# A dense stage rebuilt around the tensor engine, with eight expert tiles placed among its last steps

## What was changed

1. Residuals. `xbo` (x + bo) is multiplied by the identity into the PSUM bank to which the projection is then added; for the second residual `x1T` times the identity is added to the feed-forward result in its bank. `beta1 + b2` is folded into `x1T`, and a correction of `b1` is computed once. The two additions on VectorE and the product and sum that GpSimd made (`x1b`) are gone.
2. Normalisations 1 and 2 are applied by ScalarE out of PSUM, with scale and shift; VectorE computes the moments, the scale and the shift, and two passes over a chunk for g2 and the outer residual.
3. The attention of all four chunks comes early; buffers hold four chunks instead of two. Banks are assigned anew.
4. The steps of expert tiles 0 to 7 are entries of the three order lists, among the steps of chunks 2 and 3. Tiles 0 to 3 use one bank for each product where the loop uses two. The buffers of the tile loop lie on top of `qT` and `xbo`.
5. Of the `keep_warm` calls before the loop, 6, 22, 6 and 3 products are gone and 2 and 4 are added; the 16 after the loop stay.

```diff
 PE_ORDER = [
-    ("attend", 0), ("attend", 1), ("turn", 0), ("project", 0), ("turn", 1), ("project", 1),
...
-    ("gate_turn", 2), ("gate", 2), ("route", 2), ("gate_turn", 3), ("gate", 3), ("route", 3)]
+    ("residual", 0), ("attend", 0), ("attend", 1), ("turn", 0), ("residual", 1), ("project", 0), ("attend", 2),
+    ("turn", 1), ("attend", 3), ("turn", 2), ("project", 1), ("norm1_turn", 0), ("residual", 2), ("up0", 0),
+    ("up1", 0), ("project", 2), ("up2", 0), ("up3", 0), ("turn", 3), ("norm1_turn", 1), ("down", 0), ("up0", 1),
+    ("up1", 1), ("up2", 1), ("norm1_turn", 2), ("up3", 1), ("residual", 3), ("project", 3), ("down", 1),
+    ("gate_turn", 0), ("up0", 2), ("gate", 0), ("up1", 2), ("up2", 2), ("route", 0), ("up3", 2),
+    ("norm1_turn", 3), ("down", 2), ("gate_turn", 1), ("up0", 3), ("gate", 1), ("up1", 3), ("up2", 3),
+    ("route", 1), ("count", 0), ("up3", 3), ("down", 3), ("gate_turn", 2), ("gate", 2), ("route", 2),
+    ("rows", 0), ("first", 0), ("second", 0), ("gate_turn", 3), ("rows", 1), ("hidden", 0), ("gate", 3),
+    ("first", 1), ("rows", 2), ("second", 1), ("third", 0), ("first", 2), ("second", 2), ("rows", 3),
+    ("hidden", 1), ("route", 3), ("third", 1), ("rows", 4), ("first", 3), ("second", 3), ("rows", 5),
+    ("first", 4), ("hidden", 2), ("rows", 6), ("first", 5), ("hidden", 3), ("second", 4), ("second", 5),
+    ("third", 2), ("rows", 7), ("first", 6), ("hidden", 4), ("third", 3), ("first", 7), ("third", 4),
+    ("hidden", 5), ("second", 6), ("second", 7), ("hidden", 6), ("third", 5), ("rows", 8)]
...
+SINGLE = 4
...
+        def single(i):
+            return i < SINGLE or (i - SINGLE) % 2 == 1
         def a_bank(i):
-            return bank[3 + i % 2]
+            return bank[0 if single(i) else 5]
         def b_bank(i):
-            return bank[5 + i % 2]
+            return bank[1 if single(i) else 6]
...
+                elif stage == "norm1":
+                    act.wait_ge(s["scale1_ready"], c + 1)
+                    for j in range(TC):
+                        ins = nc.scalar.activation(xn1[:, c, j * D:(j + 1) * D], r1(c, j), ACT.Identity,
+                                                   bias=shift[:, 0, c, j:j + 1], scale=rstd[:, 0, c, j:j + 1])
...
+                elif stage == "norm2":
+                        ins = nc.scalar.activation(u3[:, c * TC + j, :], r2(j), ACT.Identity,
+                                                   bias=shift[:, 1, c, j:j + 1], scale=rstd[:, 1, c, j:j + 1])
...
+                if stage == "residual":
...
+                    nc.tensor.matmul(projected(c)[:, :], ident, chunk(xbo, c), start=True, stop=False)
...
+                elif stage == "down":
...
                     for j in range(TC):
+                        nc.tensor.matmul(r2(j), x1T[:, c, j * P:(j + 1) * P], ident, start=True, stop=False)
                         for f in range(FC):
...
                 elif stage == "gate_turn":
-                    if c == CH - 1:
-                        keep_warm(5, 22)
...
-                    nc.vector.tensor_tensor(tiles(r1[:, b, :]), tiles(projected(c)[:, :]), chunk(xbo, c),
-                                            ALU.add).then_inc(s["r1_ready"], 1)
...
-                    nc.vector.tensor_tensor(r2, bank[7][:, :], x1b[:, b, :], ALU.add).then_inc(s["r2_ready"], 1)
...
+                    link(nc.vector.tensor_tensor(chunk(u3, c), chunk(u3, c), over_tiles(g2_b[:, :]), ALU.mult))
+                    nc.vector.tensor_tensor(chunk(u3, c), chunk(u3, c), chunk(x[:, :, 0:D], c),
+                                            ALU.add).then_inc(s["u3_ready"], 1)
...
-            for i in range(TILES):
+            for i in range(UNROLL, TILES):
```

More of the change, by code:

```diff
@@ L41 @@
 EARLY_CHUNKS = 2
-CNT = 256
 C_ID, C_MASK, C_HEAD, C_TRI, C_ONES = 0, P, 2 * P, 2 * P + HEADS, 3 * P + HEADS
@@ new lines @@
+DVE_ORDER = [
+    ("queries", 3), ("attend", 0), ("low", 0), ("attend", 1), ("moments1", 0), ("attend", 2), ("scale1", 0),
+    ("attend", 3), ("moments1", 1), ("low", 1), ("scale1", 1), ("low", 2), ("moments1", 2), ("low", 3),
[4 rows of a table added]
+    ("gate", 2), ("residual", 3), ("moments3", 3), ("prefix", 2), ("scale3", 3), ("route", 2), ("rows", 0),
+    ("gated", 0), ("rows", 1), ("gate", 3), ("prefix", 3), ("rows", 2), ("gated", 1), ("result", 0),
+    ("gated", 2), ("rows", 3), ("late0", 0), ("route", 3), ("rows", 4), ("late1", 0), ("rows", 5), ("gated", 3),
+    ("late2", 0), ("result", 1), ("late3", 0), ("rows", 6), ("gated", 4), ("rows", 7), ("result", 2),
+    ("gated", 5), ("result", 3), ("result", 4), ("gated", 6), ("gated", 7), ("result", 5), ("rows", 8)]
@@ L92 @@
+SINGLE = 4
+N_VEC = 8
 HALF = E * F // 2
@@ L167, in build @@
             gate_w = db("gate_w", [P, E])
[L168 to L171, removed]
+            bq, g1, beta1, b2, bq1, bb = (db(n, [P, 1]) for n in ("bq", "g1", "beta1", "b2", "bq1", "bb"))
+            b1, b1c = db("b1", [P, FC]), db("b1c", [P, FC])
+            bk1_b, bv_b, bo_b, g2_b, beta2_b = (db(n, [P, D]) for n in ("bk1_b", "bv_b", "bo_b", "g2_b", "beta2_b"))
             x = db("x", [P, NT, ROW])
@@ L174, in build @@
             qT = db("qT", [P, CH, CW])
-            kb, ek, kk, eq, q1, att = (pair(n) for n in ("kb", "ek", "kk", "eq", "q1", "att"))
-            r1, xn1, x1T, x1b = ek, kk, eq, q1
-            attT, r2 = kb[:, 0, :], kb[:, 1, :]
+            xn1, x1T, att = (db(n, [P, CH, CW]) for n in ("xn1", "x1T", "att"))
+            attT = pair("attT")
+            kb, ek, kk = attT, xn1[:, 0:2, :], xn1[:, 2:4, :]
+            eq, q1 = x1T[:, 0:2, :], x1T[:, 2:4, :]
             x2T = db("x2T", [P, CW])
@@ L186, in build @@
             fill = db("fill", [P, E + SPARE, ROW])
[L188 to L192, removed]
+            xs = db("xs", [P, UNROLL, ROW])
+            xsh, xsl = (db(n, [P, 2, P], F32R) for n in ("xs_high", "xs_low"))
+            sil, hid = qT[:, 0:2, :], qT[:, 2:4, :]
+            hidT = xbo[:, 0:NT // 2, :].rearrange("p (u f) d -> p u (f d)", u=2)
+            ys = xbo[:, NT // 2:NT, :]
         thr, gap, keep, expg = (sb(n, [P, NT, TOPK, E]) for n in ("thr", "gap", "keep", "expg"))
@@ L241, in logits, with positions, counts, r1 @@
         def logits(c):
-            return bank[4 if c % 2 == 0 else 2][:, 0:TC * E].rearrange("p (n e) -> p n e", n=TC)
+            return bank[2][:, 0:TC * E].rearrange("p (n e) -> p n e", n=TC)
+        def positions(c):
+            return bank[(4, 4, 6, 2)[c]][:, 0:E]
+        def counts(m):
+            return bank[1 + m][:, E:2 * E]
         def numerators(c):
-            return bank[7 if c == 1 else 0]
+            return bank[(7, 6, 5, 7)[c]]
         def denominators(c):
-            return bank[4 if c == 1 else 1]
+            return bank[4 - c % 2][:, 0:TC * HEADS]
         def projected(c):
-            return bank[{0: 5, 1: 6}.get(c, 1)]
+            return bank[(1, 0, 1, 0)[c]]
+        def r1(c, j):
+            return projected(c)[:, j * P:(j + 1) * P]
+        def r2(j):
+            return bank[7][:, j * P:(j + 1) * P]
         def yab_chunk(c):
@@ L386, in high @@
                 nc.scalar.copy(ewh[h // 2][:, o:o + HALF], ew[h // 2][:, o:o + HALF]).then_inc(s["high_ready"], 1)
[L388 to L424, removed]
@@ L449, in a_hid @@
                 nc.scalar.copy(hidT[:, i % 2, :], hidT_bank(i)[:, :]).then_inc(s["hidT_ready"], 1)
-            for i in range(TILES + 1):
+            for stage, c in ACT_ORDER:
+                if stage == "turn":
+                    act.wait_ge(s["attT_psum"], c + 1)
+                    if c >= 2:
+                        act.wait_ge(s["r_psum"], c - 1)
+                    nc.scalar.copy(attT[:, c % 2, :], bank[2][:, :]).then_inc(s["attT_ready"], 1)
+                elif stage.startswith("deviation"):
+                    deviation(int(stage[-1]), c)
+                elif stage == "norm1":
[3 more added lines that the diff above has]
+                                                   bias=shift[:, 0, c, j:j + 1], scale=rstd[:, 0, c, j:j + 1])
+                    ins.then_inc(s["xn1_ready"], 1)
+                elif stage == "norm1_turn":
+                    act.wait_ge(s["xn1T_psum"], c + 1)
+                    if c == 0:
+                        act.wait_ge(s["bb_ready"], 1)
+                    nc.scalar.activation(x1T[:, c, :], bank[3][:, :], ACT.Identity, bias=bb[:, 0:1],
+                                         scale=g1[:, 0:1]).then_inc(s["x1T_ready"], 1)
+                elif stage.startswith("up"):
+                    f = int(stage[-1])
+                    act.wait_ge(s["h_psum"], FC * c + f + 1)
+                    if c == 0:
+                        act.wait_ge(s["b1_ready"], 1)
+                    else:
+                        act.wait_ge(s["y_psum"], c)
+                    nc.scalar.activation(hT[:, f, :], bank[5 + f % 2][:, :], ACT.Relu,
+                                         bias=b1c[:, f:f + 1]).then_inc(s["h_ready"], 1)
+                elif stage == "norm2":
```

(207 more changed lines are left out.)

339 lines of the change are left out of this document (88 added, 251 removed), and 16 rows, old and new, of tables (ACT_ORDER, DVE_ORDER).

## The program it belongs to

```
# first layer
a  = x + linear_attention(x) @ Wo + bo
x1 = layer_norm(a, g1, beta1)
y  = relu(x1 @ W1 + b1) @ W2 + b2
x  = layernorm(x + layer_norm(x1 + y, g2, beta2))
# second layer
logits = x @ gate_w                       # [T, 8]; top 2 with a softmax over near logits
h   = silu(x @ w1[e]) * (x @ w3[e])       # F = 512
out = sum over the two experts of mult * (h @ w2[e])
x   = layernorm(x + out)
```

## The kernel as it stood

| | |
|---|---|
| time, median of 3 | 256.96 us (254.38 to 259.06) |
| the profiled execution | 255.48 us, span 253.6 us |
| granted TensorE clock, mean | 0.918 |
| busy PE, DVE, ACT, POOL | 220.5, 152.1, 110.9, 100.1 us |

### Its profile

One profiled execution on the slowest core, in us unless ns is written; L12 is line 12 of the kernel. 1 busy time (PEld: TensorE's weight loads), 2 busy tenths in 40 slices (PEclk: granted clock), 3 DMA queues, 4 the chain that ended last, 5 costly groups with the idle time before them and its releaser, 6 DMA issues.

```text
span 253.6 us, 4886 instructions
## 1 busy us (share of the span) xinstructions
PE 220.5 (87%) x1366; PEld 186.0 (73%) x1366; DVE 152.1 (60%) x551; ACT 110.9 (44%) x223; POOL 100.1 (39%) x102
## 2 busy tenths in 40 slices
PE   0689688899496996989999999999999999999790
PEld 0577578587364865978788888888888888888480
DVE  2066978787929899884856434443444334436674
ACT  2137871534243174061544454444454454445043
POOL 8172604912103077777773334333433333334000
PEclk9999955999959798695999999999999999999996
DMA  6969970000000011124332111111112111100814
GB/s 137 237 222 392 322 190 0 0 3 1 0 0 0 4 42 53 58 63 108 114 97 73 44 43 44 48 52 51 44 42 64 43 44 42 43 24 31 277 67 155
DMA packets 19304, 20.76 MB, mean 82 GB/s; under 512 B 2928, under 2 KB 13168, under 8 KB 19280
## 3 DMA queue, kind: packets, MB, share of 16 engines
q1 hardware_dynamic: 15568, 14.06, 19.0%
q0 software_dynamic: 2592, 5.15, 6.6%
q10 hardware_dynamic: 1120, 1.25, 1.5%
HBM read 13.71 MB, written 6.73 MB: 81 GB/s over the span
## 4 chain that ended last, share of the span: by engine, by line
PE 66%; DVE 19%; DMA 6%; issue 3%; ACT 3%; POOL 1%; ACTq 1%; DVEq 0%; POOLq 0%; SPq 0%
PE bank L682 13%; PE bank L638 7%; PE bank L639 7%; PE bank L640 7%; PE bank L673 6%; PE bank L579 4%; DMA bq<-in_L_attn_bq 3%; PE bank L729 3%; DVE stats L864 3%; DVE rows L998 2%; PE bank L560 2%; PE bank L487 2%; PE bank L506 2%; DMA yab<-routed_results 2%; PE bank L547 2%
## 5 line engine op out<-in xcount | busy, mean ns | idle before, releaser
L783 POOL DMA_INDIRECT routed_results<-ys,xs x39 | 37.7, 967 | 65.6 <-DVE ys L1075 65.0
L682 PE MATMUL bank<-ew,hidT 128*128 x312 | 41.4, 275 | 0.7 <-DVE ys L1075 0.6
L443 ACT ACTIVATE sil<-bank 128x512 f32<-128x512 f32 x39 | 23.4, 599 | 40.7 <-PE bank L640 40.7
L682 PEld LDWEIGHTS bank<-ew,hidT 128*128 128x128 f32 x312 | 37.9, 192 | 1.1 <-issue 1.1
L638 PE MATMUL bank<-ew_high,xs_high 128*128 x78 | 38.1, 488 | 0.2 <-DVE xs_low L1062 0.2
L775 POOL DMA_INDIRECT routed_rows<-rows,dest x32 | 31.3, 979 | 15.8 <-issue 8.8
L1062 DVE TENSOR_TENSOR xs_low<-bank,xs_high 128x128 fp32r<-128x128 f32 x39 | 11.4, 291 | 41.4 <-PE bank L640 37.6
L449 ACT COPY hidT<-bank 128x512 f32<-128x512 f32 x39 | 22.9, 587 | 19.6 <-PE bank L673 19.6
L639 PE MATMUL bank<-ew_low,xs_high 128*128 x78 | 31.4, 402 | 0.0
L640 PE MATMUL bank<-ew_high,xs_low 128*128 x78 | 31.2, 400 | 0.0
L1071 DVE TENSOR_TENSOR hid<-sil,bank 128x512 f32<-128x512 f32 x39 | 26.4, 678 | 1.8 <-PE bank L640 1.7
(11 more groups left out here) (173 smaller groups left out, 367.9 us busy)
## 6 DMA issues: line engine op xcount, KB each, us to landing
ew<-in_L_ffn_w SPq DMA_DIRECT2D x2, 2048.0 KB, 10.8
xs<-routed_rows SPq DMA_DIRECT2D x39, 65.0 KB, 1.9
x<-in_L_attn_x SPq DMA_DIRECT2D x4, 256.0 KB, 7.4
yab<-routed_results SPq DMA_DIRECT2D x2, 512.0 KB, 6.4
yab<-routed_results ACTq DMA_DIRECT2D x2, 512.0 KB, 7.0
out<-fin SPq DMA_DIRECT2D x4, 256.0 KB, 2.5
routed_results<-ys,xs POOLq DMA_INDIRECT x39, 2.4
routed_rows<-fill SPq DMA_DIRECT2D x8, 65.0 KB
```

What stands on the lines that cost most here:

```text
L443: nc.scalar.activation(sil[:, i % 2, :], a_bank(i)[:, :], ACT.Silu).then_inc(s["sil_done"], 1)
L682: mm = nc.tensor.matmul(bank[7][:, 0:D], hidT[:, b, f * P:(f + 1) * P], ew[2][:, bass.ds(wcol + f * D, D)], start=(f == 0), stop=(f == FC ...
L783: nc.gpsimd.indirect_dma_start(y_dram[:, :], bass.IndirectOffsetOnAxis(xs[:, u, D:D + 1].bitcast(I32), 0), ys[:, u % YS, :], None).then_in ...
```

## A guess before measuring

TensorE was taken as never idle from 118 us on, so the gain lies before: 24.6 us room less 10.0 for residuals and 6 idle gives 8.6, plus 4 from the clock: 12.5 us gain, 244.5 us, between 235 and 254.

## Timing with the edit

Change in run time: -3.2%.

| | before | after |
|---|---|---|
| time, median of 4 | 257.14 us (254.38 to 259.06) | 248.10 us (246.68 to 249.01) |
| span of the profiled execution | 253.6 us | 247.2 us |
| granted TensorE clock, mean | 0.918 | 0.950 |
| busy PE, DVE, ACT, POOL, us | 220.5, 152.1, 110.9, 100.1 | 212.9, 135.7, 122.1, 84.8 |

The ratio of the times is 0.9678, 95% interval 0.9583 to 0.9773: 3.2% faster, and the medians lie 9.0 us apart. The execution of 259.06 us is a slow one, over 1.5% above the fastest of its kernel, and stays out of the ratio.

The account below looks back on a forecast made before the run.

Parts of the forecast that it names:

- Tiles fill the idle time: Dense stage, 35 to 118 us: eight expert tiles, 22.3 us, can be placed into TensorE's idle time and dummies, 24.6 us.
- the sum: TensorE, 35 to 118 us: 24.6 us of room less 10.0 for residuals, 6 us left idle, gives 8.6 us.
- the way to the other side: Tiles in fixed order stall the last chunks' steps, four sharing one bank each: about 260 us; chance of slower 0.08.
- Dummies are room: Before the tile loop, 35 to 118 us: 13.1 us of dummy identity products on TensorE count as room for tiles.
- VectorE is relieved: Dense stage: about 21 us of VectorE's 67.3 us is taken away, some 6 us given back; ScalarE takes the passes.
- TensorE pays 10 us for the residuals: Dense stage: four 512-column products, 5.3 us, and sixteen 128-column ones, 4.7 us, are added on TensorE.
- The clock gives 4 us: Dense stage, granted clock 0.81: tiles in place of waits lift the clock somewhat, an estimated 4 us.
- Tile 9 near 129 us: Second bound: ninth tile needs chunk 3's rows, 8 descriptors at 0.983 us plus some 4 us; 129 instead of 140 us.

## Afterwards

### Why the prediction was right in its number and wrong in its mechanism

The prediction was 244.5 us, 235 to 254, and the change took 248.1 us beside 257.1 before. The main cause of the gain is the new order of the dense stage's steps, with the banks that it uses. With the eight tiles behind the dense stage and the new order the kernel took 243.1 us (0.9504 of before); with the same instructions in the old order it took 254.9 us (1.0 of before). That the time landed 3.6 us from the forecast is luck in good part: the forecast gain of 12.5 us came from another place than the measured 9.0 us. The step of the prediction that failed is its sum: that idle time and dummies are room, 24.6 us of it, which the eight tiles fill.

- **Tiles fill the idle time.** With the tiles put back behind the dense stage the kernel was faster, not slower: 243.1 us. The placing, with the single banks of tiles 0 to 3 that belong to it, costs about 4.5 us (0.9678 - 0.9504, of 257 us). Nor did idle time go: from 35 to 118 us TensorE stood for 11.4 us before and for 13.0 us after, where the sum left 6. Tile 0 is ready to be read only when GpSimd has scattered chunk 1's rows; TensorE's fixed list puts it in front of chunk 3's turn and gate, so TensorE stood 6.1 us, to 97.2 us, for the rows; with the tiles behind it turned chunk 3 from 94.5 us on, inside that wait, and with the tile steps ahead only from 101.1 us on. Chunk 3's routing then moved from 103.0 to 112.1 us, 6.6 us of it with the turn and 2.5 us among the tile steps behind the turn, and tile 8, which needs chunk 3's rows, to 129.4 from 126.0 us. The prediction named such a stall as the way to the other side, about 260 us, and gave the shared banks as its reason; the stall happened, in front of tile 0's rows, and the gain ahead of it was larger. What the shared banks cost was not tested alone.
- **Dummies are room.** With the 37 dummies taken out of the kernel before and nothing put in their place, four executions took 255.6, 260.3, 260.5 and 261.2 us beside 254.8 to 257.6: no gain. In the longest of them, the profiled one, TensorE stood idle for 10.2 us from 95 to 118 us instead of 3.3, so dummies there had filled waits. Their 13.1 us could be won only together with those waits.
- **VectorE is relieved.** True as busy time (67.3 to 58.1 us from 35 to 118 us, with early tile steps in it), worth little as time: with normalisations 1 and 2 back on VectorE the kernel took 248.3 us, and tile 8 started 2.2 us later. Only parts were put back, one at a time.
- **TensorE pays 10 us for the residuals.** The term's working has a slip: sixteen products at twice 0.295 us are 9.4 us and not 4.7. The size came out near all the same, since the products overlap: busy for 4.1 us (first residual, L667) and 6.4 us (second, L721) in the changed kernel. As a cost in time it did not show for the half that was tested: with the first residual back on VectorE and its products gone the kernel took 248.1 us. The second residual was not tested by itself.
- **The clock gives 4 us.** The lift was larger, from 0.80 to 1.00 between 35 and 75 us. It does not come from the change's six early dummies: without them the clock there was 1.00 still. With the new instructions in the old order it was 0.96, with TensorE idle for 5.2 of 40 us. Behind the hole at 91 to 97 us it is lost again: 0.58 from 98 to 104 us. The Trainium skill, "TensorE: Matmul & The Clock Gate", section "What's actually happening", says that the array runs at 1.2 or 2.4 GHz and that activity releases the throttle. The trace agrees: behind that hole float32r products follow each other every 0.43 us from 99.0 to 101 us, and after more work every 0.23 us from 104 us on.
- **Tile 9 near 129 us** (the tile numbered 8). It started at 129.4 us, by errors that cancelled, which is luck: its chunk was routed at 112.1 and not near 116 us, and from routing to tile it was 16.0 us to its turn and 17.1 to its first product, not 12. Eight scatters took 1.27 us each and not 0.98, since 0.30 us lies between two of them that the busy time does not hold; and the load waited 1.9 us more for tile 0's results to be scattered, since that scatter reads its addresses from the buffer that tile 8 is loaded into. The Trainium skill, "Perfetto Trace Analysis", section "DMA Instruction — SWDGE (GPSIMD)", says that the profiler's interval of such an instruction ends with its descriptors, not with the data; here the instruction shows 0.97 us and its data land 2.3 us after issue.

What in the order does it is open between the early attention of all chunks and the finer interleaving of the other steps; they were undone together, with a change of bank and some waits that go with the late attention. In the old order VectorE waited 5.2 us for the products of chunk 2's late attention, and these started right behind the products ahead of them in the list, without a wait for a bank. That the new instructions make part of the new order possible (banks, buffers of four chunks) is likely and was not tested either.

### What to carry to other kernels

When every engine has a fixed list, look at what stands behind each step that waits for something far away: a tile that depends on a scatter, a load and a table should not stand ahead of work that is ready, least of all work from which the next scatter starts. Before counting idle time as room, ask which chain made it; in a stage of dependent steps the order in which chunks take turns was worth 5% here, and two moves of work between engines, undone one at a time, nothing that the times show. Count a row of GpSimd's indirect transfers by the distance of their starts (1.27 us here), not by busy time (0.97 us), and add 4.3 us here from the end of the last scatter (92.9 us) to the first product on the rows read back (97.2 us). Then ask what else the read waits for: where a buffer is used again, the scatter that frees it must not stand behind others that are not ready (1.9 us here).

### What the runs showed of the hardware

Here a TensorE that was kept busy (39.0 of 40 us) held the full clock, 1.00, with six dummies ahead of the stretch and without them. A hole of 6.1 us was followed by about 5 us at the half level. One of 1.9 and 0.8 us was followed by full speed at first (products 0.24 us apart from 129.7 us) and then by some 3 us at the half level (0.43 us apart from 130.7 us, 0.23 us apart from 133.9); that is of the size of the 1.3 us that the loop lost. The indirect scatters of GpSimd started 1.27 us apart, each shown as 0.97 us busy.
